# Linear attention: keys and values first, query chunks around the sum over tokens, weights loaded in two parts

### Which function is being tuned?

```python
def _reference_tuple_inner(x, w_qkv, w_proj, b_proj):
    B, N, C = x.shape                      # 1, 1250, 768
    H = NUM_HEADS                          # 12
    D = C // H
    qkv = (x @ w_qkv).reshape(B, N, 3, H, D)
    ...
    q = jax.nn.elu(q) + 1.0
    k = jax.nn.elu(k) + 1.0
    attn = jnp.einsum('bhnd,bhmd->bhnm', q, k)
    attn = attn / jnp.sum(attn, axis=-1, keepdims=True)
    out = jnp.einsum('bhnm,bhmd->bhnd', attn, v)
    ...
```

### What does the change do?

Keys and values are projected first. Two query chunks follow, then the sum over tokens, then the third query chunk, then the outputs. The weights are loaded and given back with two pairs of semaphores, one for keys and values and one for queries. VectorE takes the key banks first, two maxima ahead of each, then the query chunks; two maxima lie between the query chunks and eight behind the last one (before: six ahead of the queries, eight between the banks, three ahead of the masked sum and three behind). The reciprocal and the normalization of the pass before move with them. TensorE waits for a bank of the pass before only where it writes it, and SyncE's loop over the passes is written out. The same semaphore waits are renumbered.

```diff
--- before.py
+++ after.py
@@ -1007,8 +1007,10 @@
         masked = own_part(N // 2)[0:TT].bitcast(BF16)
         pair_max = g.sb(c, "pair_max", [TT, NT, 2], F32)
         ones_s = g.sem("mix0_ones")
-        loaded = g.sem("mix0_w_loaded")
-        w_used = g.sem("mix0_w_used")
+        kv_loaded = g.sem("mix0_kv_loaded")
+        q_loaded = g.sem("mix0_q_loaded")
+        kv_used = g.sem("mix0_kv_used")
+        q_used = g.sem("mix0_q_used")
         projected = g.sem("mix0_projected")
         lows = g.sem("mix0_lows")
         exps = g.sem("mix0_exps")
@@ -1040,7 +1042,7 @@
             @block.sync
             def _(sp):
                 def spread(q):
-                    sp.wait_ge(taken, 3 * q + 4)
+                    sp.wait_ge(taken, 3 * q + 3)
                     for h in range(2):
                         sp.dma_start(few[NT * h:NT * (h + 1), :], den[64 * h:64 * h + 1, :]).then_inc(gathered, 16)
                     sp.wait_ge(inv_s, q + 1)
@@ -1050,10 +1052,15 @@
                         sp.dma_start(den[64 * h:64 * h + 64, :],
                                      inv_dram[NT * h:NT * (h + 1), :].rearrange("(o b) n -> o (b n)", o=1).partition_broadcast(64)).then_inc(inv_loaded, 16)
 
+                def load_w(p, n, landed):
+                    sp.dma_start(w[:, :, n], w_qkv.rearrange("(k f) (n m) -> f k n m", f=P, n=3)[:, :, n, p * P:(p + 1) * P]).then_inc(landed, 16)
+
                 def body(p, q):
-                    sp.wait_ge(w_used, p + 1)
-                    for n in range(3):
-                        sp.dma_start(w[:, :, n], w_qkv.rearrange("(k f) (n m) -> f k n m", f=P, n=3)[:, :, n, bass.ds(p * P, P)]).then_inc(loaded, 16)
+                    sp.wait_ge(kv_used, p + 1)
+                    for n in (1, 2):
+                        load_w(p, n, kv_loaded)
+                    sp.wait_ge(q_used, p + 1)
+                    load_w(p, 0, q_loaded)
                     for h in range(2):
                         if q is not None:
                             sp.wait_ge(maxed, n2 * q + NT * (h + 1) + 1)
@@ -1062,50 +1069,67 @@
                     if q is not None:
                         spread(q)
 
-                pairs(sp, body)
+                for p in range(KT):
+                    body(p, p - 1 if p else None)
                 spread(KT - 1)
 
             @block.gpsimd
             def _(pool):
                 pool.memset(v1[:, :, P:2 * P], 1.0).then_inc(ones_s, 1)
-                pool.sem_inc(w_used, 1)
+                pool.sem_inc(kv_used, 1)
+                pool.sem_inc(q_used, 1)
                 pool.sem_inc(maxed, 1)
-                pool.sem_inc(taken, 1)
 
             @block.tensor
             def _(pe):
                 pe.wait_ge(ones_s, 1)
-                with pe.Fori(0, KT) as p:
-                    pe.wait_ge(loaded, 48 * p + 48)
-                    pe.wait_ge(taken, 3 * p + 1)
-                    project_T(pe, ps[0:3], w[:, :, 0], src).then_inc(projected, 1)
+
+                def body(p, q):
+                    def queries(n):
+                        c0, wd = CHUNKS[n]
+                        for kk in range(KT):
+                            op = pe.matmul(ps[n][:, 0:wd], w[:, kk, 0], src[:, kk, c0:c0 + wd], start=(kk == 0), stop=(kk == KT - 1))
+                        op.then_inc(projected, 1)
+
+                    pe.wait_ge(kv_loaded, 32 * p + 32)
                     for t in range(NT):
+                        if t % 2 == 0 and q is not None:
+                            pe.wait_ge(taken, 3 * q + min(max(t // 2, 1), 3))
                         for kk in range(KT):
                             op = pe.matmul(ps[3 + t // 2][0:TT, (t % 2) * 256:(t % 2) * 256 + 256],
                                            src[:, kk, t * TT:(t + 1) * TT], w[:, kk, 1:3, :],
                                            start=(kk == 0), stop=(kk == KT - 1))
                         if t % 2:
                             op.then_inc(projected, 1)
-                    pe.wait_ge(projected, 6 * p + 6)
-                    pe.sem_inc(w_used, 1)
-                    pe.wait_ge(elus, 8 * p + 8)
+                    pe.wait_ge(projected, 8 * p + 5)
+                    pe.sem_inc(kv_used, 1)
+                    pe.wait_ge(q_loaded, 16 * p + 16)
+                    queries(0)
+                    queries(1)
+                    pe.wait_ge(elus, 8 * p + 5)
                     for t in range(NT):
                         op = pe.matmul(ps[3][:, 0:256], k[:, t], v1[:, t], start=(t == 0), stop=(t == NT - 1))
                     op.then_inc(kv_sum, 1)
+                    queries(2)
+                    pe.wait_ge(projected, 8 * p + 8)
+                    pe.sem_inc(q_used, 1)
                     pe.wait_ge(kv_s, 2 * p + 2)
                     for n, (c0, wd) in enumerate(CHUNKS):
+                        pe.wait_ge(elus, 8 * p + 5 + n + 1)
                         pe.matmul(ps[4 + n][:, 0:wd], kv[:, 1], query[:, c0:c0 + wd], start=True, stop=True)
                         pe.matmul(ps[n][:, 0:wd], kv[:, 0], query[:, c0:c0 + wd], start=True, stop=True).then_inc(outs, 1)
+
+                pairs(pe, body)
 
             @block.scalar
             def _(act):
                 def body(p, q):
+                    for b in range(5):
+                        act.wait_ge(lows, 8 * p + b + 1)
+                        act.activation(k_low[:, 2 * b:2 * b + 2], k_low[:, 2 * b:2 * b + 2], ACT.Exp).then_inc(exps, 1)
                     for n, (c0, wd) in enumerate(CHUNKS):
-                        act.wait_ge(lows, 8 * p + n + 1)
+                        act.wait_ge(lows, 8 * p + 5 + n + 1)
                         act.activation(q_low[:, c0:c0 + wd], q_low[:, c0:c0 + wd], ACT.Exp).then_inc(exps, 1)
-                    for b in range(5):
-                        act.wait_ge(lows, 8 * p + b + 4)
-                        act.activation(k_low[:, 2 * b:2 * b + 2], k_low[:, 2 * b:2 * b + 2], ACT.Exp).then_inc(exps, 1)
 
                     for n, (c0, wd) in enumerate(CHUNKS):
                         act.wait_ge(outs, 3 * p + n + 1)
@@ -1140,34 +1164,32 @@
                             dve.tensor_tensor_reduce(masked[:, :], a1_wide[:, h], g.no_edge[:, b], 1.0, -BIG,
                                                      ALU.subtract, ALU.max, pair_max[:, b, h:h + 1]).then_inc(maxed, 1)
 
-                    most(0, 6)
-                    if q is not None:
-                        invert(q)
-                    dve.wait_ge(projected, 6 * p + 1)
-                    for n, (c0, wd) in enumerate(CHUNKS):
-                        dve.tensor_scalar(q_low[:, c0:c0 + wd], ps[n][:, 0:wd], 0.0, None, ALU.min).then_inc(lows, 1)
-
-                    for n, (c0, wd) in enumerate(CHUNKS):
-                        dve.wait_ge(exps, 8 * p + n + 1)
-                        dve.scalar_tensor_tensor(out=query[:, c0:c0 + wd], in0=ps[n][:, 0:wd], scalar=0.0, in1=q_low[:, c0:c0 + wd],
-                                                 op0=ALU.max, op1=ALU.add).then_inc(elus, 1)
                     for b in range(5):
-                        dve.wait_ge(projected, 6 * p + b + 2)
+                        most(2 * b, 2 * b + 2)
+                        if b == 1 and q is not None:
+                            invert(q)
+                        if b == 3 and q is not None:
+                            norm(q)
+                        dve.wait_ge(projected, 8 * p + b + 1)
                         kvb = ps[3 + b][0:TT, 0:512].rearrange("p (t n m) -> p t n m", t=2, n=2)
                         dve.tensor_scalar(k_low[:, 2 * b:2 * b + 2], kvb[:, :, 0], 0.0, None, ALU.min).then_inc(lows, 1)
                         dve.tensor_copy(v1[:, 2 * b:2 * b + 2, 0:P], kvb[:, :, 1])
-                        if b < 4:
-                            most(6 + 2 * b, 8 + 2 * b)
-                        if b == 1 and q is not None:
-                            norm(q)
-                        dve.wait_ge(exps, 8 * p + b + 4)
+                        dve.wait_ge(exps, 8 * p + b + 1)
                         dve.scalar_tensor_tensor(out=k[:, 2 * b:2 * b + 2], in0=kvb[:, :, 0], scalar=0.0, in1=k_low[:, 2 * b:2 * b + 2],
                                                  op0=ALU.max, op1=ALU.add).then_inc(elus, 1)
-                    most(14, 17)
-                    dve.wait_ge(kv_sum, p + 1)
-                    for n in range(2):
-                        dve.tensor_tensor(kv[:, n], ps[3][:, n * P:(n + 1) * P], g.pair_mask[:, :], ALU.mult).then_inc(kv_s, 1)
-                    most(17, n2)
+                    for n, (c0, wd) in enumerate(CHUNKS):
+                        if n == 2:
+                            dve.wait_ge(kv_sum, p + 1)
+                            for h in range(2):
+                                dve.tensor_tensor(kv[:, h], ps[3][:, h * P:(h + 1) * P], g.pair_mask[:, :], ALU.mult).then_inc(kv_s, 1)
+                        dve.wait_ge(projected, 8 * p + 5 + n + 1)
```

(7 more changed lines are left out.)

### What does the profiler show before the change?

The page is one execution under the profiler, slowest core; times in us unless marked ns, Lnnn a source line. Parts: engine busy times, 40 slices in busy tenths (PEclk is TensorE's granted clock), DMA queues, the critical chain, the costliest instruction groups (busy, mean ns, idle before and its releaser), DMA issues. The chain is left out here.

```text
span 3166.8 us, 31221 instructions
## 1 busy us (share of the span) xinstructions
PE 2722.2 (86%) x10263; PEld 1760.2 (56%) x10263; DVE 1647.4 (52%) x2729; ACT 762.8 (24%) x1348; POOL 94.3 (3%) x105
## 2 busy tenths in 40 slices
PE   3665799977888849899999969799999999895998
PEld 2334576743343435555677745467667667553665
DVE  7554578735999953600265646435344344264332
ACT  0112111102565621100011116232332332210111
POOL 0000000000000000000000000200000000000222
PEclk9996999988999959999999979799999999896999
DMA  0004212141112001100101010300000000267542
GB/s 4 0 0 129 63 47 70 47 122 49 49 47 64 24 10 34 35 0 0 39 17 33 12 35 1 117 15 24 20 5 24 20 5 9 62 167 260 143 83 47
DMA packets 96321, 153.08 MB, mean 48 GB/s; under 512 B 19162, under 2 KB 70594, under 8 KB 95588
## 3 DMA queue, kind: packets, MB, share of 16 engines
q1 hardware_dynamic: 90168, 133.40, 14.3%
q0 software_dynamic: 6048, 18.31, 2.7%
HBM read 121.80 MB, written 32.63 MB: 49 GB/s over the span
## 5 line engine op out<-in xcount | busy, mean ns | idle before, releaser
L955 PE MATMUL bank<-gat_ring,ft_one 125*128 125x418 f32 x720 | 279.3, 529 | 64.2 <-DVE gat_ring L905 64.1
L1916 PE MATMUL bank<-att_prob,att_v 125*128 125x418 f32 x720 | 306.0, 514 | 6.7 <-ACT att_raw L1967 6.7
L2017 DVE TENSOR_REDUCE att_top<-bank 125x1 f32<-125x418 f32 x360 | 201.2, 589 | 134.8 <-PE bank L1887 133.1
L1959 ACT ACTIVATE att_prob<-bank 125x418 f32<-125x418 f32 x360 | 160.6, 522 | 367.5 <-PE bank L1905 367.3
L955 PEld LDWEIGHTS bank<-gat_ring,ft_one 125*128 125x128 f32 x720 | 130.3, 191 | 211.2 <-DVE gat_ring L905 106.8
L1140 DVE CUSTOM_DVE_ANT_0 counts_T<-a_wide,no_edge 125x1250 bf16<-125x1250 f32 x120 | 174.9, 1458 | 33.6 <-DVE pair_max L1140 14.6
L868 ACT ACTIVATE gat_ring<-gat_ring,a_cols 125x1250 f32<-125x1250 f32 x120 | 159.3, 1335 | 126.0 <-DVE gat_ring L900 125.2
L900 DVE SCALAR_TENSOR_TENSOR gat_ring<-v_wide,a_shift,u_wide 125x1250 f32<-125x1250 f32 x120 | 179.9, 1501 | 9.2 <-DMA v_wide<-uv_rows_dram 9.2
L443 PE MATMUL bank<-mix_proj_w,o_T 128*125 128x384 f32 x480 | 160.3, 496 | 20.3 <-DMA mix_proj_w<-in_L_mix_w_proj_dram 16.1
L905 DVE SCALAR_TENSOR_TENSOR gat_ring<-gat_ring,counts_T 125x1250 f32<-125x1250 f32 x120 | 173.3, 1445 | 0.2 <-ACT gat_ring L868 0.2
L1887 PE MATMUL bank<-att_k_a,att_q_a 128*125 128x418 f32 x360 | 165.6, 505 | 8.0 <-DVE att_k_b L2001 3.5
(11 more groups left out here) (399 smaller groups left out, 3810.8 us busy)
## 6 DMA issues: line engine op xcount, KB each, us to landing
moe_w<-in_L_ffn_w_dram SPq DMA_DIRECT2D x16, 1152.0 KB, 13.9
counts_T<-in_L_mix_w_qkv_dram SPq DMA_DIRECT2D x18, 384.0 KB, 4.3
mix_w<-in_L_mix_W_qkv_dram SPq DMA_DIRECT2D x18, 384.0 KB, 3.4
att_w<-in_L_ffn_qkv_w_dram SPq DMA_DIRECT2D x18, 384.0 KB, 4.3
a_wide<-a_rows_dram SPq DMA_DIRECT2D x12, 546.9 KB
u_wide<-uv_rows_dram SPq DMA_DIRECT2D x12, 546.9 KB
v_wide<-uv_rows_dram SPq DMA_DIRECT2D x12, 546.9 KB
counts_dram<-counts_T SPq DMA_DIRECT2D x1, 5468.8 KB
```

The costliest lines, as they stand in the source:

```text
L955: op = pe.matmul(ps[3 * h + n][:, 0:w], ft_one[:, h, j], ring[:, i % SLOTS, c0:c0 + w], start=(j == 0), stop=(j == NT - 1))
L1916: op = pe.matmul(ps[n][:, 0:wd], v[r % 2][:, j, h:h + 2], prob[:, i % 2, c0:c0 + wd], start=(j == 0), stop=(j == NT - 1))
L1959: act.activation(prob[:, i % 2, c0:c0 + wd], ps[3 + n][0:TT, 0:wd], ACT.Exp, scale=0.125).then_inc(exped, 1)
L2017: dve.tensor_reduce(top[:, t, n:n + 1], bank[0:TT, 0:wd], AX_X, ALU.max).then_inc(side_free, 1)
```

### How fast was the old version?

| what | value |
|---|---|
| time, median of 3 runs | 3163.74 us (3160.99 to 3164.9) |
| the profiled execution | 3168.57 us, its span 3166.8 us |
| TensorE busy (matmul) | 2722.2 us, 86% of the span |
| VectorE busy | 1647.4 us, 52% |
| ScalarE busy | 762.8 us, 24% |
| this stage, first weight load to last normalization | 331.63 to about 658.5 us of the span |
| mean granted TensorE clock | 0.938 of full speed |

### What was expected?

TensorE was taken as nearly saturated, with VectorE then ending each pass last; five passes 2.0 us shorter give 10 us, the first gains more, the end gives some back: 3157.5 us, 8 in 10 within 3151 to 3164.

### Faster or slower?

Change in run time: -0.24%.

| | before | changed |
|---|---|---|
| time, median | 3165.45 us (10 runs, 3160.99 to 3166.5) | 3157.72 us (10 runs, 3151.41 to 3163.1) |
| ratio | | 0.9976, 95% interval 0.9966 to 0.9986 |
| span of the profiled execution | 3166.8 us | 3149.7 us |
| first weight load of the stage issued | 331.63 us | 329.00 us |
| first matmul of the stage | 339.58 (7.95 behind the load) | 333.96 (4.96 behind) |

The change makes the kernel 7.7 us faster; by the interval the saving is between 4.4 and 10.8 us. The two profiled executions differ by 17.1 us, more than that: 2.63 us of it already stand at the first weight load, ahead of everything that was changed, and 5.52 us come behind the next stage's projection, in code that both kernels share. So the stage is read from its own first load on.

A forecast was written before the change was run, and what follows sets the result against it.

The forecast's parts named there:

- The three idles are filled, and the pass shortens by 2.0 us to 48.8: TensorE in each pass: idles of 1.42, 0.58 and 1.01 us vanish; the pass falls from 50.84 to 48.8 us.
- what then ends last is VectorE: Within a pass, VectorE readies the keys after about 39.0 us, some 1.5 us later than TensorE, which waits.
- the summed 38.5: VectorE's chain from last query elu to keys: 15.2 us maxima and pass end, 21.4 key banks, about 2.3 reciprocal and normalization.
- The first pass gains more: First pass: queries move behind and its keys wait for two of three weight loads; no size given.
- The end gives some back: the reciprocal comes 13.9 us after the last query elu: End of the stage: eight maxima, 13.9 us, now follow the last elu before the last reciprocal.
- So the reciprocal comes 5 to 7 us earlier: Stage's last reciprocal: at 643 to 644.5 instead of 649.64, with the last query elu at about 629 to 630.5.
- Behind it nothing changes: Everything after the stage's last reciprocal was to stay as before; no gain or loss.

### Why the forecast of the total held, and which of its steps missed

The main cause of the saving is that TensorE, whose own work makes nearly all of each of the six passes, lost most of its idle time. Before the change it stood still three times a pass (1.42, 0.58 and 1.01 us), and a pass took 50.85 us; with query chunks between the keys and their sum and with keys first it took 48.34 us. With one of the three idles put back by itself (a wait for all copied outputs before the next keys) the pass took 49.48 us and the kernel 3162.79 us, against 3157.72 with the change and 3165.45 before it. With the sum moved directly behind keys and values, so that no query chunk hides VectorE's last keys, TensorE idled 8.82 us ahead of a sum and the kernel took 3210.8 us. Counted from the first weight load, the last outputs come 17.75 us earlier: five passes of 2.51 us less give 12.55, the first pass the other 5.2. Of this, 6.88 us are given back behind the last pass.

*The three idles are filled, and the pass shortens by 2.0 us to 48.8.* Right in kind, small in size: 2.5 us a pass. The step that missed is "what then ends last is VectorE", with TensorE waiting 1.5 us for the last keys. VectorE does end last, but only just: the sum starts 0.03 us after TensorE could have started it, 8.53 us from the start of the two query chunks in the changed kernel, 8.50 where VectorE had less ahead of it. VectorE's chain, from the last query elu to the last key elu, was 37.84 us (573.62, one pass of 48.34 before the elu at 621.96, to 611.46) in place of the summed 38.5 (39.0 up to the sum, less the 0.48 us from the start of the elu to the sum). Most of that is the end of the pass, which cost 2.57 us from one maximum to the next and not the 3.06 read before; that row was the longest of its kind, as the four other ends of a pass before the change had 2.66 to 2.78. TensorE for its part was ready 38.3 us after the last query elu, where the prediction has 37.5 (39.0 less 1.5). Of these 0.8 us, 0.29 are an idle ahead of the query chunks that the sum left out; where the rest lies is not shown. With VectorE relieved of 5.2 us a pass, by halving eight of its maxima, the pass was 48.25 us: TensorE alone makes it that long.

*The first pass gains more.* Right. The first matmul starts 4.96 us behind the first weight load in place of 7.95, and 2.05 of these 2.99 us are the split wait (the keys wait for two of the three weight blocks): with all three awaited it started 7.01 us behind the load. What made the other 0.94 was not tried. With that one wait put back the kernel took 3162.1 us, and the stage's last reciprocal came 3.3 us later; 2.05 us of that were the later start, the rest the clock's later rise in that run, which the five other edits do not show to that extent (first keys of 28.93 us, in the others 27.61 to 28.31). The Trainium skill's Perfetto Trace Analysis, section DMA Optimizations, says that splitting transfers into smaller ones may let some of them start sooner. No run here splits a transfer: the three were separate already, and only the wait was split.

*The end gives some back: the reciprocal comes 13.9 us after the last query elu.* Right: 14.18 us. The eight maxima behind that elu delay the end of the stage by 6.9 us (10.13 us from the last output copy to the reciprocal, 3.25 before). With two of them moved into a 3.7 us wait of VectorE the distance was 10.86 us and the kernel took 3153.61 us; the interval of its ratio to the kernel before, 0.9949 to 0.9977, overlaps that of the change, 0.9966 to 0.9986.

*So the reciprocal comes 5 to 7 us earlier.* Too small: 10.87 us, counted from the stage's first load. The last query elu was put at 629 to 630.5; it came at 621.96, which is 624.6 when the stage's earlier start in that profile (2.63 us) is taken out. Five passes that were 0.46 us shorter than forecast make 2.3 us of the difference; the rest falls to the first pass, for whose gain the prediction gives no number.

*Behind it nothing changes.* In the traces this missed the other way. From the last normalization to the first matmul behind the next stage's projection it was 86.66 us before (657.08 to 743.74) and 88.74 with the change (643.42 to 732.16). Of these 2.1 us, 1.1 lie between the issue of that stage's weights and its first matmul (3.20 before, 4.32 after, 4.2 to 4.8 in the five other traced kernels that project keys first and the sum behind query chunks), and 1.0 in its matmuls (79.18 and 80.15 us). The 1.0 is the clock: the granted clock was 0.50 in the first two us of these matmuls and 0.73 in the next two before the change, with it 0.50 in the first four and 0.74 in the next two. This is not tied to the change, as the six edits of the changed kernel took 79.16 to 80.56 us for the same matmuls. Nor is it the longer idle of TensorE in front of that stage (23.92 us, 16.08 before): with 24.05 us of idle, in the run that put one wait back, the matmuls took 79.16. There is one trace of the kernel before. Why the weights land later was not tried and stays open.

The measured 7.7 us (4.4 to 10.8) fit 10.9 us won in the stage less 2.1 lost behind it. The forecast of 6.2 us came near because a stage gain that was taken too small met a loss that was not foreseen; that is luck.

### What carries over to other kernels?

Where one engine is nearly saturated, list its idles within one repetition: what is filled with its own independent work is won in every repetition (here 2.5 us a pass out of 3.0 of idle), as long as the other engines' chain comes out even. Then look at the last repetition: work moved behind the last result cost next to nothing here while the loop ran (halving the eight maxima changed a pass from 48.34 to 48.25 us), and delayed the end by 6.9 us. A cheap place for it is a wait of the same engine inside the repetition: with two maxima moved there the last reciprocal came 3.3 us sooner after the last query elu, and the kernel took 3153.61 us in place of 3157.72.

### What did the runs show of the hardware?

With the sum directly behind the keys TensorE idled 8.82 us, and afterwards the granted clock was 0.50 (1.2 GHz) for at least 4.3 us before it was 1.00 (2.4 GHz) again, so that 20 records took 6.71 us in place of 4.48. After an idle of 1.01 us it stayed at 1.00 (where TensorE again waited for all copied outputs before the next keys). The Trainium skill's TensorE: Matmul & The Clock Gate, part The HAM clock gate, names these two rates, the lower one for an idle array; the rows agree. So this idle cost 2.2 us beyond itself; the four other passes of that run with an idle of 8.6 to 9.0 us had sums of 5.99 to 7.53 us, 1.5 to 3.1 more than 4.48.

Where TensorE waits for its own last matmul, to give weights back, the changed kernel shows an idle of 0.29 us ahead of the query chunks (none in the first pass) and of 0.30 to 0.38 us ahead of the outputs. With all three weight blocks awaited at the start of a pass, no idle is listed ahead of the query chunks although this wait was kept, so the 0.29 us are not its fixed price.
